# VectorE's comparison of a weight chunk, moved three score tiles behind its scaling

### What is the reference?

```python
x = x + attn(layernorm(x))          # x: 8 x 512 x 256, 32 heads of 8, f32
x = x + ffn(layernorm(x))

# attn: scores = q k / sqrt(8) + rel_bias; softmax; values; output projection
# ffn:
def ternary_quant(w, g=64):         # w_gate_up 2048x256, w_proj 256x1024
    w = w.astype(bfloat16)
    scale = clip(mean(abs(w_g), -1), 1e-8)     # w_g: groups of 64
    q = clip(round(w_g / scale), -1, 1)
    return w + ((q * scale) - w)
gu = x @ ternary_quant(w_gate_up).T
h = silu(gate) * up
return rms_norm(h) @ ternary_quant(w_proj).T
```

### What does the change do?

The comparison of chunk `b`, which followed the chunk's scaling directly (ahead of tile 2 of unit 3 + b), now stands ahead of tile 5 of the same unit. Nothing else is changed.

```diff
 SUM_AT = {(3 + b, 2): b for b in range(STEPS)}
 
+OVER_AT = {(3 + b, 5): b for b in range(STEPS)}
+
 RAW_AFTER = {n: n for n in range(RAWS)}
@@
             for i in range(UNIT):
                 if (u, i) in SUM_AT:
                     quantise["scales"](dve, SUM_AT[u, i], bank_of("sum", SUM_AT[u, i], 0))
-                    quantise["over_half"](dve, SUM_AT[u, i])
+                if (u, i) in OVER_AT:
+                    quantise["over_half"](dve, OVER_AT[u, i])
                 if (u, i) == (1, 0):
                     d["late_rows"]()
```

### Where does the old version spend its time?

The page is one execution under the profiler, slowest core; times in us unless marked ns, Lnnn a source line. Parts: engine busy times, 40 slices in busy tenths (PEclk is TensorE's granted clock), DMA queues, the critical chain, the costliest instruction groups (busy, mean ns, idle before and its releaser), DMA issues.

```text
span 210.7 us, 3962 instructions; the slowest of 8 cores (202.9 to 210.7 us)
## 1 busy us (share of the span) xinstructions
PE 188.2 (89%) x1387; PEld 80.1 (38%) x1387; DVE 149.1 (71%) x392; ACT 109.5 (52%) x173; POOL 106.5 (51%) x175
## 2 busy tenths in 40 slices
PE   4989589998898997998998988999998887999993
PEld 2734234332232222222222322222222265888882
DVE  2759926999888889889579888667950889423321
ACT  3134112557668558747277668536877634453340
POOL 5613623353769869948826866681900012343441
PEclk9999958999999999998599999589999999999999
DMA  5664337058541561510401211001002000000101
GB/s 133 184 132 107 96 96 216 18 131 266 182 100 53 153 193 47 175 65 9 132 3 50 90 53 50 29 2 51 26 7 77 0 0 0 3 0 0 53 2 50
DMA packets 9309, 15.99 MB, mean 76 GB/s; under 512 B 1568, under 2 KB 5961, under 8 KB 9289
## 3 DMA queue, kind: packets, MB, share of 16 engines
q1 hardware_dynamic: 7913, 12.03, 18.7%
q0 software_dynamic: 944, 3.41, 6.0%
q10 hardware_dynamic: 432, 0.30, 0.5%
HBM read 10.85 MB, written 3.93 MB: 70 GB/s over the span
## 4 chain that ended last, share of the span: by engine, by line
PE 61%; DVE 27%; issue 4%; ACT 3%; POOL 2%; DMA 1%; POOLq 0%; DVEq 0%; ACTq 0%
DVE ps L807 13%; PE ps L943 12%; PE ps L894 11%; PE ps L913 8%; PE ps L1251 7%; PE ps L1264 6%; DVE w_over L323 5%; PE ps L922 5%; PE ps L679 3%; DVE w_scale L318 3%; PE ps L654 2%; DVE row_max L807 2%; ACT probs L847 1%; DMA rel_sb<-in_rel_x 1%; PE ps L934 1%
## 5 line engine op out<-in xcount | busy, mean ns | idle before, releaser
L807 DVE CUSTOM_DVE_ANT_0 ps<-ps,toep 128x512 f32<-128x512 f32 x128 | 85.8, 711 | 18.3 <-PE ps L894 17.6
L847 ACT ACTIVATE probs<-ps 128x1024 f32<-128x1024 f32 x64 | 65.3, 1023 | 44.2 <-PE ps L922 43.8
L894 PE MATMUL ps<-k_op,q_op 72*128 72x512 bf16 x120 | 48.4, 406 | 7.1 <-DVE row_max L807 7.0
L913 PE MATMUL ps<-q_op,k_op 123*128 123x512 bf16 x128 | 40.4, 398 | 0.4 <-ACT probs L847 0.4
L943 PE MATMUL ps<-probs,v_st 128*16 128x512 f32 x256 | 35.5, 622 | 0.6 <-ACT probs L847 0.6
L894 PEld LDWEIGHTS ps<-k_op,q_op 72*128 72x128 bf16 x120 | 11.7, 99 | 47.4 <-DVE row_max L807 28.0
L770 POOL CAST max_parts<-row_max 128x8 bf16<-128x8 f32 x16 | 3.5, 216 | 36.8 <-DVE row_max L807 36.8
L922 PE MATMUL ps<-near_t,hot 96*32 96x160 bf16 (+2 forms) x512 | 21.1, 238 | 0.0
L807 DVE DVE_READ_ACCUMULATOR2_ANT row_max<- 128x1 f32 x128 | 17.8, 139 | 0.0
L1123 DVE TENSOR_TENSOR probs<-probs,ps 128x256 f32<-128x256 f32 x16 | 6.7, 420 | 15.3 <-PE ps L1251 12.1
L922 PEld LDWEIGHTS ps<-near_t,hot 96*32 96x32 bf16 x512 | 7.9, 95 | 25.3 <-issue 25.3
(11 more groups left out here) (125 smaller groups left out, 242.8 us busy)
## 6 DMA issues: line engine op xcount, KB each, us to landing
q_op<-parts_scr SPq DMA_DIRECT2D x8, 288.0 KB
k_op<-parts_scr SPq DMA_DIRECT2D x24, 96.0 KB
w_raw<-in_w_gu POOLq DMA_DIRECT2D x4, 512.0 KB, 6.1
ctx_scr<-ctx_sb SPq DMA_DIRECT2D x7, 256.0 KB, 2.0
parts_scr<-split SPq DMA_DIRECT2D x12, 128.0 KB, 3.7
w_raw<-in_w_p POOLq DMA_DIRECT2D x2, 512.0 KB, 6.4
wqk<-in_wqk_t SPq DMA_DIRECT2D x2, 384.0 KB, 6.9
x_sb<-in_x SPq DMA_DIRECT2D x2, 256.0 KB, 3.9
```

The costliest lines, as they stand in the source:

```text
L807: nc.vector.tensor_tensor_reduce(out=ps[:, bank, :], in0=ps[:, bank, :], in1=toep[:, P * qt:P * qt + S][:, ::-1], scale=1.0, scalar=-3.0e3 ...
L847: nc.scalar.activation(probs[:, T * pair + kt], ps[:, bank:bank + 2, :], ACT.Exp).then_inc(exp_done, 1)
L894: nc.tensor.matmul(ps[:, bank_of("tile", u, i), :], q_op[0:QK_ROWS, head, P * qt:P * qt + P], k_op[0:QK_ROWS, head, :], start=True, stop=T ...
L913: last = nc.tensor.matmul(ps[:, shift_bank(u, kt) + s, :], k_op[0:ALL_ROWS, head, P * kt:P * kt + P], q_op[0:ALL_ROWS, head, :], start=Tru ...
```

### How long did it take before?

| | |
|---|---|
| time, median of 3 runs | 212.0 us (211.72 to 212.66) |
| profiled execution: its own time | 212.4 us |
| profiled execution: span of the slowest core (core 3) | 210.7 us, mean granted clock 0.951 |
| fastest core (core 2) | 202.9 us, mean granted clock 0.999 |
| core 3: TensorE, VectorE busy | 188.2 us (89%), 149.1 us (71%) |
| core 3: ScalarE, GpSimd busy | 109.5 us (52%), 106.5 us (51%) |
| chain of waits, by engine | TensorE 61%, VectorE 27%, issue 4%, ScalarE 3% |
| `over_half` on VectorE (line 323) | 12 times, 697 to 1503 ns, median 817 ns; 5% of the chain |
| `scales` on VectorE (line 318) | 3% of the chain |
| row maxima on VectorE (line 807) | 128 times, 711 ns each; 13% of the chain |

### What was predicted before the run?

VectorE and TensorE were taken to set the pace in turns in attention with weight quantisation, about 47 to 140 us. The sum was 212.0 - 5.4 (order) + 1 (GpSimd) + 1 (clock) = 208.6 us, range 205.5 to 212.0 us.

### What happened to the run time?

Faster: a run takes 4.0% less time than it did.

| | before | after |
|---|---|---|
| time, median | 212.33 us (4 runs) | 204.67 us (4 runs) |
| ratio | | 0.960, 95% interval 0.954 to 0.966 |
| profiled execution: slowest core | 210.7 us (core 3) | 201.2 us (core 5) |
| fastest core | 202.9 us | 198.0 us |
| granted clock over the cores | 0.951 to 0.999 | 0.972 to 0.991 |

One of the four runs after took 218.8 us with two cores at a clock of 0.85; it is left out of the ratio but not of the median, so the medians differ by 7.7 us only.

A forecast was written before the change was run, and what follows sets the result against it.

The forecast's parts named there:

- What bounds the stretch: Attention with weight quantisation, about 47 to 140 us: VectorE and TensorE set the pace in turns; VectorE idles 0.62 us before tile 6.
- The gain in the order, 5.4 us: Tiles 2, 3 and 4 start earlier, the comparison moves into VectorE's slack: 0.6 us in each of about nine full-clock units.
- 1 us taken off the gain for longer comparisons beside GpSimd: Behind tile 4 the comparison more often meets GpSimd's long products than in its old place; costs 1 us.
- 1 us taken off the gain for the clock, as TensorE works more densely: TensorE working more densely may be granted a little less clock; costs 1 us.
- These stretches of half clock: Units at half clock hold a large share of the 13.7 us of waits but give nothing; TensorE alone sets their length.
- The other side, 213.5 us through one more fall of the clock: Denser TensorE loses one more clock stretch on the slowest core, some 4 us; 1.5 us comparisons use up the gain; slower 0.13.

### Why the forecast of 208.6 us was too high: the clock rose instead of falling

**The main cause.** The kernel became 4% faster (ratio 0.960, which is 8.4 us; the medians are 212.3 and 204.7 us) by two effects of one thing. VectorE's comparison no longer stands ahead of the score tiles for whose banks TensorE is waiting. First, on cores whose clock stayed full it takes 81.1 us in place of 86.9 us from the first scaling of a weight chunk to the last, 5.8 us less. Second, TensorE's pauses behind the comparison, which were 0.5 to 1.2 us in nearly every unit, shrank or went, and with them the falls of its granted clock to half in the middle of attention. They had cost the slowest core of before 5.3 us (92.2 against 86.9 us), and the time is the slowest core's. The 10.3 us between the two slowest cores in this stretch (92.2 and 81.9 us) are 5.8 + 5.3, less 0.8 us which the slowest core of after, core 5, loses in one unit to a comparison of 1.69 us. Outside the stretch it gives back another 0.8 us, above all to a fall of the clock near 160 us.

**What bounds the stretch: right.** The forecast had VectorE and TensorE set the pace in turns: VectorE up to tile 2 with the comparison in its way, then TensorE, with VectorE idle before tile 6. With the change VectorE's waits for score matmuls fell from 13.7 to 5.7 us and TensorE's for maxima from 7.0 to 2.0 us on the slowest cores, and from 8.4 to 4.5 us and 7.6 to 2.0 us on cores with a full clock.

**The gain in the order, 5.4 us: right in size, partly by luck.** It was counted as 0.6 us in each of nine units, because two at half clock were to give nothing. It was 5.8 us over the eleven distances between scalings at full clock, 0.52 us each: a little less in each, in more of them. It did not lie evenly: 0.94, 0.78, 0.85 and 0.84 us in the first four, 0.22 and 0.55 us in the next two, 0.70 us in two of the later ones, and only 0.06 us in the three that took 7.2 us before. With the comparison left out altogether the stretch took 78.4 us, so 2.7 us of its cost are left, most of it in units where VectorE has no gap.

**1 us taken off the gain for longer comparisons beside GpSimd: wrong as a rule, met on the slowest core.** The twelve comparisons took 12.2 to 13.7 us on a core before (13.3 in the mean) and 11.9 to 13.4 us after (12.5 in the mean), and GpSimd's busy time went from 106.5 to 106.2 us. But which of them met a product changed. On the slowest core their sum rose from 12.2 to 13.4 us, and one of them cost 0.8 us: it started 0.02 us after a product, took 1.69 us, and its unit took 7.83 us. On a core where the two started 0.01 us apart the product took 1.71 us and the comparison 0.69 us, and the unit took 7.08 us. The Trainium skill's page "SBUF — State Buffer", section "SBUF: two separate sides", says that GpSimd and a VectorE operation with two SBUF inputs share a port pair as an exclusive lock, held for the whole instruction, so that the other fully blocks. The trace agrees with that in kind: the same comparison takes 0.69 us alone and 1.49 us where it starts 0.21 us after a GpSimd product of 1.15 us, so it grew by 0.80 us where 0.94 us of the product were left.

**1 us taken off the gain for the clock, as TensorE works more densely: the step that failed.** It had the wrong sign, and it was the largest miss: where 1 us was to be lost, the slowest core gained 5.3 us in this stretch. The rows that hint at it were in the trace of before: on the slowest core the clock fell at 98 us, behind a pause of TensorE of 0.76 us, and at 132 us, behind one of 0.68 us; on five other cores it fell behind the pause of 1.20 us near 80 us. Since TensorE paused in nearly every unit, the rows alone do not prove it. The cores differed by 7.8 us (202.9 to 210.7 us) because falls of the clock hit them differently: 5.3 us of it lay in this stretch, where one core had none and the slowest had two, and 2.8 us ahead of it, where only the slowest of these two had a fall near 26 us. These stretches of half clock were taken as given (the units there "give nothing, because TensorE alone sets their length"), when the change could remove them.

**How that was shown.** With three dummy matmuls of zeros in TensorE's pause, and VectorE's work as before, the falls between 50 and 140 us went from all eight cores, and the kernel took 209.5 us in place of 212.6 us, the median of the kernel before over all its runs. With the comparison directly behind tile 2, TensorE paused 1.25 to 1.46 us five times on each core. The clock fell to half behind 35 of these 40 pauses, the mean over each core was 0.934 to 0.955, and the kernel took 217.1 us, longer than before the change. With five dummy matmuls in those pauses it took 206.0 us. So the same order of VectorE's work differs by 11 us by whether TensorE idles. What the runs show is that the falls in this stretch go when its pauses are filled, not that every pause brings one: in the kernel after, pauses of 1.58 and 1.54 us near 54 us, in which TensorE waited for a transfer, were followed by none. The Trainium skill's page "TensorE: Matmul & The Clock Gate", Part 1, says that the throttled clock is the default and that activity releases it. These three runs agree in direction, since between 60 and 140 us the clock stayed at 1.00 as soon as the pauses held work.

**The other side, 213.5 us through one more fall of the clock: its mechanism exists, its trigger was wrong.** Falls did make one variant slower than the kernel before, but by pauses and not by dense work. In the change itself the pauses of TensorE behind the comparison became smaller.

**What stays open.** What besides a pause decides on a fall: the same pause of 1.20 us was followed by one on five cores of eight, and those of 1.58 and 1.54 us by none. Then the second unit, which after the change takes 7.08 us on two cores and 7.8 to 8.8 us on the others. On two of these, the slowest among them, the chain of waits names the comparison of 1.69 us; on the other four it names the transfer of the maxima's rows. No run tested that. Nor was a place other than the two tried, so that ahead of tile 5 need not be the best one.

### What carries over to other kernels?

When two engines alternate over a short rotation of buffers, put an operation of the one that uses none of the buffers where the other has the most work that doesn't depend on it. Its place can matter more than its length. Then read the granted clock by slices on every core, and ask what TensorE did just before each fall: if it paused, shortening the pause can give the pause and the half-speed stretch behind it. Filling the pauses without moving anything else tests that. A pause that cannot be removed can be filled with matmuls of zeros into an unused part of a bank; that alone gave about 3 us here, and 11 us where the pauses were longer.

### What was not expected of the hardware?

- Pauses of TensorE of only 1.25 to 1.46 us, in a stretch where it is otherwise busy nearly all the time, were followed by 3.4 or 6.8 us at half clock in 35 of 40 cases. The falls began between 0.2 us before TensorE resumed and 1.8 us after it. Pauses of 0.5 to 1.2 us were followed by a fall on some cores and not on others: within one execution of the kernel before, a core had none, one or two. And pauses of 1.54 and 1.58 us near 54 us, in the kernel after, were followed by none.
- Matmuls of zeros into half of the output partitions count as work in this: with three of 512 columns in each pause (0.83 us in the trace) no core's clock fell in the middle of attention.
- VectorE's comparison and a GpSimd product that start within 0.02 us of each other: once the comparison took 1.69 us (0.69 us alone) and the product 1.16 us, once the product took 1.71 us and the comparison 0.69 us. In this kernel that decided on 0.75 us in the length of a unit.
